# A fused vision block: four reorderings between TensorE, VectorE and ScalarE in its state-space stage

## The edit

- The reciprocal of the row statistics of slot t is taken by VectorE at the start of slot t + 1, not late in slot t.
- ScalarE takes the exponentials of the cumulative sums (ecT, etot, se) of depth 5 ahead of taps 3 and 4, not behind them. The product dts that reads se moves on VectorE from depth 5, behind conv(k, 1), to depth 6, ahead of conv(k, 3).
- TensorE takes gate projections z0 and z1 ahead of attend and renew, z2 and z3 behind them; before, all four stood behind.
- xn has two buffers in place of one, and VectorE writes it without waiting for the gate projections of the tile before.
- scaled(k, 0) moves from the end of slot depth 14 to slot depth 15, ahead of scaled(k, 1).

```diff
-        xc, sq1, xn = sb("xc", [P, CH, ST]), sb("sq1", [P, CH, ST]), sb("xn", [P, CH, ST])
+        xc, sq1, xn = sb("xc", [P, CH, ST]), sb("sq1", [P, CH, ST]), [sb(f"xn{u}", [P, CH, ST]) for u in range(2)]
@@ vector
-            for t in range(SLOTS_SSM):
+            for t in range(SLOTS_SSM + 1):
+                if t - 1 in row_slots:
+                    v.wait_ge(S["sd_in"], row_slots.index(t - 1) + 1)
+                    for part in row_parts(t - 1):
+                        ins = v.reciprocal(inv[part, :], inv[part, :])
+                    ins.then_inc(S["inv_in"], 1)
                 if t % 2:
...
                 if (k := at(t, 15)) is not None:
+                    scaled(k, 0)
                     scaled(k, 1)
...
                 if (k := at(t, 6)) is not None:
+                    v.wait_ge(S["se_in"], k + 1)
+                    v.tensor_tensor(dts[k % 2][:, :, :], se[k % 2][:, :, :], dt4[k % 2][:, :, :], ALU.mult).then_inc(S["dts_in"], 1)
                     conv(k, 3)
...
                 if (k := at(t, 5)) is not None:
                     conv(k, 1)
-                    v.wait_ge(S["se_in"], k + 1)
-                    v.tensor_tensor(dts[k % 2][:, :, :], se[k % 2][:, :, :], dt4[k % 2][:, :, :], ALU.mult).then_inc(S["dts_in"], 1)
...
-                if t in row_slots:
-                    v.wait_ge(S["sd_in"], row_slots.index(t) + 1)
-                    for part in row_parts(t):
-                        ins = v.reciprocal(inv[part, :], inv[part, :])
-                    ins.then_inc(S["inv_in"], 1)
                 if (k := at(t, 5)) is not None:
                     conv(k, 2)
...
                 if (k := at(t, 2)) is not None:
                     v.wait_ge(S["rb1_in"], 16 * (k + 1))
-                    if k:
-                        v.wait_ge(S["z_done"], NX * k)
-                    scale(xn, xc, RB1[:, 1, :], "xn_in")
-                if (k := at(t, 14)) is not None:
-                    scaled(k, 0)
+                    if k >= 2:
+                        v.wait_ge(S["z_done"], NX * (k - 1))
+                    scale(xn[k % 2], xc, RB1[:, 1, :], "xn_in")
@@ tensor (project, project_z and the dt projection read xn[k % 2])
+                if (k := at(t, 6)) is not None:
+                    for m in range(NX // 2):
+                        project_z(k, m)
                 if (n := chunk(t, 8)) is not None:
                     attend(n)
                     renew(n)
...
                 if (k := at(t, 6)) is not None:
-                    for m in range(NX):
+                    for m in range(NX // 2, NX):
                         project_z(k, m)
@@ scalar
                 if (k := at(t, 5)) is not None:
-                    tap(k, 3)
-                    tap(k, 4)
-                if (k := at(t, 5)) is not None:
                     act.wait_ge(S["ct_in"], k + 1)
...
                     act.activation(se[k % 2][:, :, :], sm[:, :, :], ACT.Exp).then_inc(S["se_in"], 1)
+                    tap(k, 3)
+                    tap(k, 4)
```

More of the change, by code:

```diff
@@ L1077, in project @@
                 for q in range(CH):
-                    mm = pe.matmul(to[:, :], w_x[:, q, m * P:(m + 1) * P], xn[:, q, :], start=(q == 0), stop=(q == CH - 1))
+                    mm = pe.matmul(to[:, :], w_x[:, q, m * P:(m + 1) * P], xn[k % 2][:, q, :], start=(q == 0), stop=(q == CH - 1))
                 mm.then_inc(S["x_done"], 1)
@@ L1083, in project_z @@
                 for q in range(CH):
-                    mm = pe.matmul(to[:, :], w_z[:, q, m * P:(m + 1) * P], xn[:, q, :], start=(q == 0), stop=(q == CH - 1))
+                    mm = pe.matmul(to[:, :], w_z[:, q, m * P:(m + 1) * P], xn[k % 2][:, q, :], start=(q == 0), stop=(q == CH - 1))
                 mm.then_inc(S["z_done"], 1)
@@ L1165, in _ @@
                     to = bank(("tab", b))
-                    for d, w, x, need, value, done in ((3, w_dt, xn, "xn_in", at(t, 3), "dt_done"), (19, w_tab, x3, "x3_in", at(t, 19), "hg_done")):
+                    for d, w, x, need, value, done in ((3, w_dt, xn[(at(t, 3) or 0) % 2], "xn_in", at(t, 3), "dt_done"), (19, w_tab, x3, "x3_in", at(t, 19), "hg_done")):
                         if value is not None:
```

## The program it belongs to

```python
# t: (16, 1024, 256); D_INNER 512, 8 heads of 64, state 64, 4 taps
def _L1_attn_ref(x, W_in, conv_w, conv_b, dt_bias, A_log, Dp, gnorm_w, norm_w, W_out):
    xn = _rmsnorm(x, norm_w, eps)
    zxbcdt = einsum('bld,ed->ble', xn, W_in)             # z (gate) 512, xBC 640, dt 8
    z, xBC, dt = ...
    xBC = silu(conv over 4 positions (xBC))
    xs, Bm, Cm = ...
    dt = softplus(dt + dt_bias)
    dA = exp(dt * -exp(A_log))
    def step(state, inp):
        state = state * dA_t + (dt_t * x_t) B_t
        y = einsum('bhpn,bn->bhp', state, C_t)
    y = ys + Dp * xs
    y = _rmsnorm(y * silu(z), gnorm_w, 1e-05)
    return x + y @ W_out.T
t = t + _L1_attn_ref(_ln_t(t), ...)
t = t + _L1_ffn_ref(_ln_t(t), ...)
```

## Where the time went without the edit

| | |
|---|---|
| median of three runs | 6079.95 us |
| the profiled execution, its time | 6089.28 us |
| its span in the trace | 6087.5 us |
| TensorE busy (matmul) | 5347.0 us, 88% of the span |
| VectorE busy | 3947.2 us, 65% |
| ScalarE busy | 2132.1 us, 35% |
| GpSimd busy | 1302.1 us, 21% |
| mean granted TensorE clock, share of full speed | 0.922 |

### One profiled run, no edit

One profiled execution on the slowest core, in us unless ns is written; L12 is line 12 of the kernel. 1 busy time (PEld: TensorE's weight loads), 2 busy tenths in 40 slices (PEclk: granted clock), 3 DMA queues, 4 the chain that ended last, 5 costly groups with the idle time before them and its releaser, 6 DMA issues. The chain is left out here.

```text
span 6087.5 us, 60544 instructions
## 1 busy us (share of the span) xinstructions
PE 5347.0 (88%) x20839; PEld 2440.3 (40%) x20839; DVE 3947.2 (65%) x7261; ACT 2132.1 (35%) x3395; POOL 1302.1 (21%) x1066
## 2 busy tenths in 40 slices
PE   6999999999115798988889898859999999999999
PEld 2333333333015343444444343424555555444444
DVE  3666666665688678887888787814666666125556
ACT  2333322332000555555655555513333333232111
POOL 0000000000000001111111111128888883430000
PEclk9999999999557889998989898879999999999999
DMA  4244233200200223333333333222222111214775
GB/s 175 80 159 162 96 153 135 76 32 18 40 4 21 72 84 99 92 94 96 94 98 89 101 89 102 78 74 49 61 52 55 52 52 51 61 53 164 232 223 190
DMA packets 361456, 564.34 MB, mean 93 GB/s; under 512 B 112176, under 2 KB 186644, under 8 KB 360504
## 3 DMA queue, kind: packets, MB, share of 16 engines
q1 hardware_dynamic: 248880, 290.35, 16.3%
q0 software_dynamic: 77696, 200.59, 9.8%
q10 hardware_dynamic: 34568, 69.49, 3.1%
HBM read 312.54 MB, written 247.66 MB: 92 GB/s over the span
## 5 line engine op out<-in xcount | busy, mean ns | idle before, releaser
L2181 PE MATMUL tail_k_h<-tail_X,tail_w 128*128 128x512 f32 x2048 | 916.8, 600 | 21.7 <-DMA tail_T<-t2F 13.5
L1850 POOL DMA_INDIRECT tail_G<-table,tail_src_i x512 | 842.8, 1646 | 185.1 <-issue 155.1
L2292 ACT ACTIVATE tail_H<-tail_k_h,tail_b 128x512 f32<-128x512 f32 x512 | 348.6, 687 | 887.2 <-PE tail_k_h L2181 886.9
L2192 PE MATMUL tail_k_o<-tail_H,tail_w 128*128 128x512 f32 x1472 | 646.7, 592 | 0.0
L2181 PEld LDWEIGHTS tail_k_h<-tail_X,tail_w 128*128 128x128 f32 x2048 | 386.6, 192 | 499.1 <-issue 467.6
L1911 DVE TENSOR_TENSOR tail_hot<-tail_lanes,tail_digits 128x16384 bf16<-128x16384 bf16 x48 | 417.2, 8693 | 257.9 <-PE tail_k_counts L2169 216.0
L404 PE MATMUL conv_pH<-conv_Y,conv_ffn 128*128 128x512 f32 x1024 | 495.9, 616 | 4.4 <-DVE conv_Y L322 2.2
L1120 PE MATMUL ssm_k_y<-ssm_CB,ssm_xdt 128*64 128x128 f32 x2048 | 247.5, 333 | 225.0 <-DVE ssm_carried L922 225.0
L2192 PEld LDWEIGHTS tail_k_o<-tail_H,tail_w 128*128 128x128 f32 x1472 | 279.7, 190 | 352.1 <-issue 352.1
L550 ACT ACTIVATE conv_H<-conv_pH,conv_ffn_b 128x512 f32<-128x512 f32 x256 | 175.9, 687 | 471.0 <-PE conv_pH L404 470.7
L727 POOL DMA_INDIRECT vstart<-ssm_VT,ssm_first x128 | 139.5, 1090 | 806.7 <-DVE ssm_VT L1019 748.7
(11 more groups left out here) (390 smaller groups left out, 8999.4 us busy)
## 6 DMA issues: line engine op xcount, KB each, us to landing
running<-conv_nothing POOLq DMA_DIRECT2D x32, 3072.0 KB, 22.1
ssm_CB<-cumT SPq DMA_DIRECT2D x128, 512.0 KB, 4.9
early<-tail_YS ACTq DMA_DIRECT2D x92, 512.0 KB
tail_YE<-early SPq DMA_DIRECT2D x23, 2048.0 KB, 17.1
ssm_EB<-ecumT SPq DMA_DIRECT2D x224, 128.0 KB, 3.7
tail_ge<-gates SPq DMA_DIRECT2D x23, 1024.0 KB, 9.0
conv_X<-x POOLq DMA_DIRECT2D x16, 1024.0 KB
t<-conv_X SPq DMA_DIRECT2D x16, 1024.0 KB, 4.0
```

Source lines behind the costliest of these rows:

```text
L1850: pool.indirect_dma_start(G[u][:, c, :], None, D["table"], bass.IndirectOffsetOnAxis(ap=src_i[u][:, c:c + 1], axis=0), bounds_check=M - 1, ...
L2181: mm = pe.matmul(k_h[m % 3][:, :], w1[:, x, k, f * P:(f + 1) * P], X[j % 2][:, k, :], start=(k == 0), stop=(k == CH - 1))
L2192: mm = pe.matmul(k_o[o][:, :], w2[:, x, f, o * P:(o + 1) * P], H[x % 2][:, f, :], start=(f == 0), stop=(f == FT - 1))
L2292: act.activation(H[x % 2][:, f, :], k_h[m % 3][:, :], ACT.Gelu, bias=b1[:, x, f:f + 1]).then_inc(M_["gelu_in"], 1)
```

## Expected

TensorE bounds the stage, its hole worth about 11 us of a 60 us period; with VectorE then the limit, a period near 53.5 us saves 6.7 x 32 = 215 us: 5865 us, 5785 to 5960 us 8 times in 10.

## Timing with the edit

Run time went down by 5.4%.

The changed kernel took 5748.28 us (median of 4 runs, 5743.75 to 5758.42) against 6079.65 us (4 runs) before: 331 us less, a ratio of 0.9457 with a 95% interval of 0.9445 to 0.9469.

What follows compares the result with a forecast made beforehand.

Steps and rivals of the forecast that it cites:

- The hole and its worth: TensorE's wait in attend for VectorE's carried, 7.0 us a tile, plus slower matmuls behind it: about 11 us a tile.
- The two sides: Ahead of attend: VectorE brings carried some 3 us sooner, TensorE has about 3.5 us of gates to do; all but closes 7 us.
- The gain won't be whole: State-space stage: period near 53.5 us, 215 us less in all, not the whole 11 us a tile.
- VectorE becomes the limit: VectorE's own time with gaps, about 51 us a tile, exceeds TensorE's about 49 us at full rate.
- the waits: VectorE's scaling of x3 and xn may wait 1 to 2 us for row statistics whose reciprocal comes about 2 us later.
- The second xn buffer: VectorE's write of xn: a second buffer takes away a further 3.3 us of its waiting.
- The feared slower end: Late broadcast rows delay xn and TensorE's projections, opening a new hole: about 2 us a tile, 6140 us; slower 0.07.

Runs made afterwards that it cites:

- changed, VectorE's waits put back: Changed kernel with the reciprocal late in its own slot, exponentials behind taps 3 and 4 and dts at depth 5 again: 5963.77 us, ratio 0.9797.

## Looking back

### Why the gain was larger than forecast

The main cause of the measured outcome: once in each of 32 tiles TensorE stood idle for 7.0 us (225.0 us in all) until VectorE had updated the state, and ran its next matmuls at half clock, 3.5 us more. The change closes that hole from both sides, down to 0.3 us, and the granted clock stays at 1.00, so both costs go: 60.3 us a tile become 50.0, and 10.3 x 32 = 329 of the 331 us measured. The gain was larger than forecast because neither VectorE nor the broadcast rows took any of it back. The account of all kernels, in us a tile (period: first to last step-size projection over 31; hole: TensorE's wait for the state over 32; rest: the period less the hole and less filler):

| kernel | time | period | hole | rest | clock in the stage |
|---|---|---|---|---|---|
| before | 6079.65 | 60.3 | 7.0 | 53.3 | 0.87 to 0.92 |
| changed | 5748.28 | 50.0 | 0.3 | 49.8 | 1.00 |
| changed, all gates behind attend again | 5967.44 | 56.8 | 3.4 | 53.4 | 0.90 to 0.93 |
| before, with the gate split alone | 5966.09 | 56.6 | 3.5 | 53.1 | 0.92 to 0.94 |
| before, hole filled with useless matmuls | 5969.51 | 56.6 | 1.0, filler 6.1 | 49.5 | 1.00 |
| changed, VectorE's waits put back | 5963.77 | 56.6 | 3.5 | 53.1 | 0.92 to 0.95 |
| changed, one xn buffer and scaled(k, 0) in its old place | 5755.79 | 50.1 | 0.3 | 49.8 | 1.00 |
| changed, exponentials and dts put back | 5927.74 | 55.7 | 2.9 | 52.8 | 0.92 to 0.95 |

- **The hole and its worth: right.** The prediction named the wait of attend for the carried state, 7.0 us a tile, and put the slow matmuls behind it at about 4 us (2.5 for attend and renew, 1.8 for the gates); they measure 3.5. It took the two together as about 11 us a tile, and they were 10.3. That their slowness follows from the idle time is shown, not argued: 6 us of useless matmuls in the hole left the state as late as before, kept the clock at full and made the kernel 116 us faster (3.6 us a tile).
- **The two sides: right, and both needed.** With everything but the gate split, or with the gate split alone, the hole shrinks to about 3.5 us and the time falls by 118 and 119 us. Each half takes its own 3.5 us and leaves the clock loss whole; only the half that comes second gets that back. So the parts are worth more together (331 us) than one by one (237).
- **"The gain won't be whole", VectorE becomes the limit at a period near 53.5 us: wrong. This is the step that failed.** The prediction gave VectorE 51 us of its own a tile, with the gaps between its instructions, and added 2.5 us of waits, 1 to 2 of them for broadcast rows that would come later; for the rest it gave no reason. The changed kernel's period is 50.0 us, and TensorE sets it: from 2100 to 3500 us TensorE is busy 1396.2 of 1400 us (49.9 us a tile) and waits 3.4 us for VectorE. VectorE is busy 1355.8 us (48.4 us a tile) and waits 13.4 us (0.5 us a tile), so its own time with gaps is 49.5 us: close behind, but not the limit. The waits were 2.0 us a tile too many, 64 us of the time, and the own time 1.5 us too much, 48 us: together 112 of the 117 us between forecast and measurement. The prediction had put the time at about 5730 us if the whole hole and its slow matmuls went, and that is what came, within 18 us.
- **Why the waits were not there.** The rows did come closer to their use, as the prediction said. In one tile of the kernel before, the reciprocal starts 15.3 us ahead of the scaling of x3, the first product that uses the rows (2981.95 and 2997.29 us); in one of the changed kernel, 10.8 us ahead (2976.15 and 2986.93 us). That was still enough: VectorE waited 0.2 us for rows in 1400. The time to spare could be read before the change: in the same stretch of the kernel before, VectorE never waited for rows. Its wait for the output projections fell too, from 76.2 to 2.6 us in 1400. That is not the clock's doing alone, for with the hole full of useless matmuls and the clock at 1.00 it was still 68.6 us.
- **The second xn buffer "takes a further 3.3 us of VectorE's waiting away": wrong about the cause.** With one buffer and its wait put back, and scaled(k, 0) in its old place, the ratio to before is 0.9459 against 0.9457. The wait for the gates, 99.5 us, had been a symptom of their ending late: the gate split alone brought it to 6.2 us, and the useless matmuls, which moved no gate and kept the clock at full, to 1.2 us.
- **The feared slower end, broadcast rows too late for the next scaling: did not come.** The reciprocal comes behind the update of carried in the changed kernel, and later against its use, yet VectorE waited 0.2 us for its rows in the 1400 us of the steady part.

What stays open: the reciprocal's place alone was not tried. With the exponentials put back the gain is 157 us, and with the reciprocal put back as well 122; how much the reciprocal would cost by itself does not follow from these two. It also stays open why VectorE's own time with gaps was counted 1.5 us too long.

### What to carry to other kernels

A hole in TensorE's work costs its length and then the matmuls behind it, and the second part does not shrink with the hole: in this kernel holes of 7.0, 3.5 and 2.9 us a tile cost 3.0 to 3.6 us more each, and with 1.0 us or less the granted clock stayed at 1.00. So judge a reordering by whether it closes a hole, not by how much it shortens it, look for independent work to put there, and expect partial steps to look poor one by one. Before waits of the old trace are carried into a forecast, ask which of them are caused by the hole itself. Before a new wait is put into it, read in the old trace how long the result lies ready before it is used.

### What was not expected of the hardware

- The clock can fall after the work has begun again: behind a hole of 2.84 us the matmuls of attend ran 0.44 us for four until 2.4 us into it, and 0.69 us only then. Behind three other holes of the same kernel the fall came within 0.5 us. The first matmul behind a hole alone does not show what the hole cost. The Trainium skill, page "TensorE: Matmul & The Clock Gate", section "HAM oscillation — how this bites in real kernels", ties the loss to the waits in the loop; the trace agrees, with this delay, of 0 to 2.4 us, on top.
- GpSimd's wait for its store of the statistics to land before the broadcast goes out fell from 155.1 us over 31 tiles (5.0 us each) to 77.7 us (2.5 us each), for the same transfer. It goes with the reciprocal's place: it is 77 to 90 us in all four kernels that take the reciprocal one slot later, and 154 to 157 us in all four that don't. Which other transfer the store met in the old place is open.
